# A transformer block with routed experts: the later weights loaded unit by unit, five expert buffers in place of four, and the experts' programs written out

**Profile.** The page is one execution under the profiler, slowest core; times in us unless marked ns, Lnnn a source line. Parts: engine busy times, 40 slices in busy tenths (PEclk is TensorE's granted clock), DMA queues, the critical chain, the costliest instruction groups (busy, mean ns, idle before and its releaser), DMA issues.

```text
span 1383.3 us, 35913 instructions
## 1 busy us (share of the span) xinstructions
PE 1329.8 (96%) x14937; PEld 646.0 (47%) x14937; DVE 874.8 (63%) x1017; ACT 656.1 (47%) x1297; POOL 213.5 (15%) x382
## 2 busy tenths in 40 slices
PE   8999959999999999999999999999999999999997
PEld 4544424444444444444443424444445777776542
DVE  3588848888888888888888805467662111111265
ACT  2326747777777777777777872121111111111000
POOL 1112400000000000000000331400001344333100
PEclk9999979999999999999999999999999999999999
DMA  5432551111111111111111325440105999999741
GB/s 187 138 96 78 178 166 39 46 29 27 46 39 46 29 28 46 39 46 29 27 50 60 93 78 172 164 162 0 63 0 175 291 339 331 336 342 344 209 185 60
DMA packets 97454, 166.39 MB, mean 120 GB/s; under 512 B 12208, under 2 KB 37936, under 8 KB 97328
## 3 DMA queue, kind: packets, MB, share of 16 engines
q1 hardware_dynamic: 85040, 138.97, 31.2%
q0 software_dynamic: 5760, 12.98, 4.0%
q10 hardware_dynamic: 6528, 12.58, 2.4%
HBM read 124.13 MB, written 39.98 MB: 119 GB/s over the span
## 4 chain that ended last, share of the span: by engine, by line
PE 86%; SPq 3%; DVE 3%; ACT 3%; issue 2%; DMA 2%; POOL 0%; DVEq 0%; POOLq 0%; ACTq 0%
PE pair L816 16%; PE pair L833 14%; PE pair L774 14%; PE pair L1560 10%; PE pair L1302 9%; PE pair L1573 6%; PE pair L1657 5%; PE pair L995 4%; PE pair L521 4%; ACT probs L915 2%; PE pair L1547 1%; SPq L673 1%; ACT o_sb L905 1%; PE pair L502 1%; PE pair L1288 1%
## 5 line engine op out<-in xcount | busy, mean ns | idle before, releaser
L891 DVE TENSOR_REDUCE rowmax<-pair 128x1 f32<-128x1024 f32 x512 | 603.2, 1218 | 88.9 <-PE pair L774 78.0
L915 ACT ACTIVATE probs<-pair 128x512 f32<-128x512 f32 x1024 | 535.6, 603 | 168.0 <-PE pair L833 166.7
L833 PE MATMUL pair<-Qa,Ka 99*32 99x512 bf16 x4096 | 407.6, 381 | 16.6 <-DMA Qa<-max_split 16.0
L774 PE MATMUL pair<-Ka,Qa 96*32 96x512 bf16 x3904 | 392.6, 381 | 0.2 <-DVE rowmax L891 0.2
L816 PE MATMUL pair<-probs,V_unit 128*32 128x512 f32 x2048 | 267.3, 595 | 5.7 <-ACT probs L915 3.2
L833 PEld LDWEIGHTS pair<-Qa,Ka 99*32 99x32 bf16 x4096 | 116.8, 97 | 175.5 <-ACT probs L915 76.8
L774 PEld LDWEIGHTS pair<-Ka,Qa 96*32 96x32 bf16 x3904 | 111.2, 97 | 176.7 <-DVE rowmax L891 82.1
L1302 PE MATMUL pair<-x1T,wsgu 128*128 128x512 f32 x320 | 144.0, 603 | 2.1 <-DVE s_hid L1390 2.1
L1560 PEld LDWEIGHTS pair<-xgT,wgu 128*64 128x64 f32 x3072 | 127.9, 137 | 26.8 <-issue 25.3
L1560 PE MATMUL pair<-xgT,wgu 128*64 128x96 f32 x3072 | 133.8, 247 | 2.7 <-issue 1.3
L1604 ACT ACTIVATE e_sig<-pair 128x192 f32<-128x192 f32 x32 | 10.6, 330 | 198.5 <-PE pair L1560 198.5
(11 more groups left out here) (165 smaller groups left out, 841.4 us busy)
## 6 DMA issues: line engine op xcount, KB each, us to landing
wgu<-in_L_ffn_w_gate_up SPq DMA_DIRECT2D x32, 1408.0 KB, 15.8
wd<-in_L_ffn_w_down SPq DMA_DIRECT2D x32, 512.0 KB
o_raw<-o_sb SPq DMA_DIRECT2D x32, 256.0 KB, 2.1
q_parts<-qk_split SPq DMA_DIRECT2D x48, 128.0 KB
Qa<-q_parts SPq DMA_DIRECT2D x32, 192.0 KB
Qa<-q_parts SPq DMA_DIRECT2D x32, 128.0 KB
total<-zero_part SPq DMA_DIRECT2D x1, 4096.0 KB, 18.2
num<-o_raw SPq DMA_DIRECT2D x16, 256.0 KB
```

Of the source, the lines that this page charges most:

```text
L774: mm = nc.tensor.matmul(pair[n % 2][c:c + 32, half * 512:(half + 1) * 512], Qa[buf][0:KR, qb, h, qt * P + c:qt * P + c + 32], Ka[buf][0:KR ...
L833: mm = nc.tensor.matmul(bank(4 + (buf + n) % 3)[c:c + 32, :], Ka[buf][0:KM, kt * P + c:kt * P + c + 32], Qa[buf][0:KM, qb, h, :], start=Tr ...
L891: nc.vector.tensor_reduce(rowmax[qb][:, n:n + 1], tile[:], AX.X, ALU.max).then_inc(s_reduced, 1)
L915: nc.scalar.activation(probs[s % 2][:, h, :], bank(4 + (buf + n) % 3), ACT.Exp).then_inc(exp_done, 1)
```

**Starting point.**

| what | value |
|---|---|
| median of three runs | 1392.08 us (1387.51 to 1394.39) |
| the profiled execution | 1385.02 us, span 1383.3 us |
| TensorE matmul busy | 1329.8 us, 96% |
| VectorE, ScalarE, GpSimd busy | 63%, 47%, 15% |
| chain that ended last | PE 86%, SyncE's queue 3%, DVE 3%, ACT 3%, issue 2%, DMA 2% |
| HBM | 124.13 MB read, 39.98 MB written, 119 GB/s over the span |
| TensorE's wait on the score matmul L833 | 16.6 us, mostly for Qa from max_split |
| program fetches (queue q8, kind instruction) | 101 packets, 1.65 MB |

**Task.**

```python
scores = einsum("bhqd,bhkd->bhqk", q, k) / sqrt(16);  probs = softmax(scores)
x = layernorm(x + einsum("bhqk,bhkd->bhqd", probs, v) @ Wo + bo)
logits = x @ gate_w.T                      # 32 experts in 8 groups; the 3 best groups are kept
topk_w, topk_idx = top_k(softmax(where(group_keep, logits, 0)), 6);  topk_w *= 16
xb  = x gathered by expert, 96 slots each (later tokens are dropped)
g, u = split(einsum("ech,ehf->ecf", xb, w_gate_up))       # f = 2 x 352
yb  = einsum("eci,eih->ech", silu(g) * u, w_down)
out = sum of topk_w * yb over each token's slots
gs, us = split(x @ ws_gate_up);  out += (silu(gs) * us) @ ws_down     # shared expert, 704 wide
x = layernorm(x + out)
```

**Patch.** The later weights are issued one load at a time at the end of units 1 to 8, and the zeroing of `total1` in four quarters in units 9 to 12; SyncE's attention program has no loop any more. Everything of an expert has five buffers, and each engine's program for the 32 experts is written out. What alternates between two copies (banks, `xgT`, `e_sig`, `e_hid`, `total`, `scattered`) now goes by the expert's parity. The rows of experts 0 and 1 are turned into banks 4 and 5 ahead of the last shared gate and up product, which takes bank 7, and are copied ahead of its SiLU; the first expert's gate and up product no longer waits for the last shared product's elementwise part. In the last stage the 64-row end of tile 14 runs ahead of tile 15's matmuls, and not paired with tile 15's.

```diff
@@ -65,7 +65,7 @@
 FP, FR = 2, 4
 EPS = 1e-5
 ROOM = 2048
-GR = 4
+GR = 5
 QB = 4
 
 
@@ -195,7 +195,7 @@
         wgu += [sb("wgu1", [P, HC, 2 * I], F32, st4)]
         wd += [sb("wd1", [P, len(FT), H], F32, st4)]
         xg = [sb(f"xg{k}", [C, H], F32, st4) for k in range(GR)]
-        sb("x1T_rest", [P, 25 * P], F32, st4)
+        sb("x1T_rest", [P, 21 * P], F32, st4)
         s_hid = [sb(f"s_hid{blk}", [P, NSF if blk > 0 else NSF - HID_FIRST, BLK], F32, st4) for blk in range(NBLK)]
         st4.close()
         st2.close()
@@ -207,6 +207,7 @@
         e_sig = [sb(f"e_sig{k}", [P, len(FT), C], F32, st6) for k in range(2)]
         e_hid = [sb(f"e_hid{k}", [P, len(FT), C], F32, st6) for k in range(2)]
         e_out = [sb(f"e_out{k}", [C, H], F32, st6) for k in range(GR)]
+        late_wd = sb("wd4", [P, len(FT), H], F32, st6)
         st6.close()
 
         st7 = ExitStack()
@@ -215,6 +216,8 @@
         wd += [sb("wd2", [P, len(FT), H], F32, st7)]
         wgu += [sb("wgu3", [P, HC, 2 * I], F32, st7)]
         wd += [sb("wd3", [P, len(FT), H], F32, st7)]
+        wgu += [sb("wgu4", [P, HC, 2 * I], F32, st7)]
+        wd += [late_wd]
         st7.close()
 
 
@@ -352,6 +355,8 @@
             return hid_first[:, f, :] if f < HID_FIRST else s_hid[0][:, f - HID_FIRST, :]
 
         def gate_bank(blk, f):
+            if blk == NBLK - 1 and f == NSF - 1:
+                return bank(7)
             return bank(6) if blk == 0 and f < AHEAD else bank(f % 2)
 
         def up_bank(blk, f):
@@ -675,24 +680,31 @@
                              o_sb[qb][:]).then_inc(o_stored[qb], 16)
 
 
-            def clear_total():
-                sp.wait_ge(spare_zero, 1)
-                sp.dma_start(total[1][0:T, :].rearrange("(p r) (a n) -> p (r a) n", p=P, a=2),
-                             zero_part[:].rearrange("p (a n) -> p a n", a=1).broadcast_to([P, 2 * T // P, H // 2]))\
-                    .then_inc(zero_stored, 16)
-
-            def load_later_weights():
-                sp.dma_start(Wo_sb[:], Wo.rearrange("(c p) n -> p c n", p=P)).then_inc(w2_loaded, 16)
-                sp.dma_start(bo_bc[:], bo.rearrange("(a n) -> a n", a=1).broadcast_to([P, H])).then_inc(w2_loaded, 16)
+            def load_later(u):
+
                 full = SI // P
-                for col, off, n in ((0, 0, full * P), (full * P, SI, full * P), (2 * full * P, full * P, TAIL),
-                                    (2 * full * P + TAIL, SI + full * P, TAIL)):
+                if u == 1:
+                    sp.dma_start(Wo_sb[:], Wo.rearrange("(c p) n -> p c n", p=P)).then_inc(w2_loaded, 16)
+                if 2 <= u <= 5:
+                    col, off, n = ((0, 0, full * P), (full * P, SI, full * P), (2 * full * P, full * P, TAIL),
+                                   (2 * full * P + TAIL, SI + full * P, TAIL))[u - 2]
                     sp.dma_start(wsgu[:, :, col:col + n],
                                  ws_gate_up[:, off:off + n].rearrange("(c p) n -> p c n", p=P)).then_inc(w2_loaded, 16)
-                sp.dma_start(wsd[:, 0:full, :],
-                             ws_down[0:full * P, :].rearrange("(c p) n -> p c n", p=P)).then_inc(w2_loaded, 16)
-                for row in (0, TAIL):
+                if u == 5:
+                    sp.dma_start(bo_bc[:], bo.rearrange("(a n) -> a n", a=1).broadcast_to([P, H])).then_inc(w2_loaded, 16)
+                if u == 6:
+                    sp.dma_start(wsd[:, 0:full, :],
+                                 ws_down[0:full * P, :].rearrange("(c p) n -> p c n", p=P)).then_inc(w2_loaded, 16)
+                if 7 <= u <= 8:
+                    row = (u - 7) * TAIL
                     sp.dma_start(wsd[row:row + TAIL, full, :], ws_down[full * P:SI, :]).then_inc(w2_loaded, 16)
+                if 9 <= u <= 12:
+                    rows = slice((u - 9) * T // 4, (u - 8) * T // 4)
+                    if u == 9:
+                        sp.wait_ge(spare_zero, 1)
+                    sp.dma_start(total[1][rows, :].rearrange("(p r) (a n) -> p (r a) n", p=P, a=2),
+                                 zero_part[:].rearrange("p (a n) -> p a n", a=1).broadcast_to([P, 2 * T // P // 4, H // 2]))\
+                        .then_inc(zero_stored, 16)
 
             def emit(u, buf, _):
                 first = known(u, 0)
@@ -713,16 +725,15 @@
                 store_o(u, 0)
                 if not known(u, UNITS - 1):
                     max_to_rows(sp, u + 1, 0, (buf + 1) % 3)
-                if first:
-                    load_later_weights()
-                    clear_total()
+                load_later(u)
                 if known(u, UNITS - 3):
                     store_inv(sp, 0)
                     load_mix(sp, 0, 0, range(0, 2))
                 if known(u, UNITS - 2):
                     load_mix(sp, 0, 1, range(0, 2))
 
-            by_units(sp, emit)
+            for u in range(UNITS):
+                emit(u, u % 3, u // 3)
             store_o(UNITS - 1, 1)
 
         def attend_pool(pool):
@@ -1275,10 +1286,14 @@
             sp.wait_ge(table_done, E // GE)
             sp.wait_ge(hot_ready, E)
             sp.wait_ge(spare_stored, 32)
-            sp.wait_ge(zero_stored, 16)
+            sp.wait_ge(zero_stored, 64)
             for k in range(2, GR):
                 load_wgu(sp, k, k)
-                load_wd(sp, k, k)
+                if k < GR - 1:
+                    load_wd(sp, k, k)
+
+            sp.wait_ge(s_gate, NSF * NBLK)
+            load_wd(sp, GR - 1, GR - 1)
 
...
@@ -1309,6 +1324,10 @@
             for blk in range(NBLK):
                 for f in range(AHEAD if blk == 0 else 0, NSF):
                     step = NSF * blk + f
+                    if step == NSF * NBLK - 1:
+                        for e in range(2):
+                            turn_rows(pe, e, e, 0, 4 + e)
+                        pe.wait_ge(table_kept, 1)
                     gate_up(pe, blk, f, lambda: tables_tensor(pe, HALVES * blk + 2 * f))
                     if step == AHEAD + 1:
                         route_tensor(pe)
@@ -1377,6 +1396,9 @@
             for blk in range(NBLK):
                 for f in range(NSF):
                     for half in range(HALVES * blk + 2 * f, HALVES * blk + min(2 * f + 2, HALVES)):
+                        if half == HALVES * NBLK - 1:
+                            for e in range(2):
+                                copy_rows(act, e, e, 4 + e)
                         if half == HALVES * blk + 2 * f and (blk > 0 or f > AHEAD):
                             shared_silu(act, blk, f)
                         if half in PARTS_AT:
@@ -1438,7 +1460,7 @@
 
             for k in range(2):
                 dve.wait_ge(x1_stored[k], 32 * (NB + 1))
-            for k in range(GR):
+            for k in range(GR - 1):
                 nc.vector.memset(wd[k][64:96, 2, :], 0.0).then_inc(gap_clear, 1)
...
@@ -1457,14 +1479,8 @@
 
         def by_rounds(eng, emit):
 
-            rounds = E // GR
-            for k in range(GR):
-                emit(k, k, 0)
-            with eng.Fori(1, rounds - 1) as r:
-                for k in range(GR):
-                    emit(GR * r + k, k, r)
-            for k in range(GR):
-                emit(E - GR + k, k, rounds - 1)
+            for e in range(E):
+                emit(e, e % GR, e // GR)
 
         def experts_sync(sp):
             def emit(e, k, r):
@@ -1477,9 +1493,9 @@
 
             by_rounds(sp, emit)
 
-        def adds(k, r):
-
-            return GR // 2 * r + k // 2 + 1
+        def adds(e):
+
+            return e // 2 + 1
...
@@ -1531,46 +1547,50 @@
                 gather(e, e)
                 columns(e, e, 0)
             pool.wait_ge(spare_stored, 32)
-            pool.wait_ge(zero_stored, 16)
+            pool.wait_ge(zero_stored, 64)
             by_rounds(pool, emit)
 
+        def turn_rows(pe, e, k, r, out):
+            pe.wait_ge(gathered[k], 16 * (r + 1))
+            if not known(e, 0):
+                pe.wait_ge(xgT_ready, e)
+            for c in range(HC):
+                last = nc.tensor.transpose(bank(out)[:, c * C:(c + 1) * C], xg[k][:, c * P:(c + 1) * P], ident[0:C, 0:C])
+            last.then_inc(xg_turned, 1)
+
         def experts_tensor(pe):
...
@@ experts_tensor and experts_scalar @@
         def experts_tensor(pe):
-            pe.wait_ge(s_hidden, NSF * NBLK + 2)
-            pe.wait_ge(table_kept, 1)
+            pe.wait_ge(s_hidden, NSF * NBLK + 1)
...
-            turn(0, 0, 0)
             up(0, 0, 0)
-            turn(1, 1, 0)
             by_rounds(pe, emit)
+
+        def copy_rows(act, e, k, out):
+            act.wait_ge(xg_turned, e + 1)
+            if not known(e, 0, 1):
+                act.wait_ge(e_up, e - 1)
+            nc.scalar.activation(xgT[e % 2][:], bank(out)[:, 0:HC * C].rearrange("p (c n) -> p c n", c=HC), ACT.Copy)\
+              .then_inc(xgT_ready, 1)
...
@@ finish_tensor @@
 
         def finish_tensor(pe):
             pe.wait_ge(s_evens, NBLK)
+
+            def down_tail(t):
```

(13 more changed lines are left out.)

**Outcome.** The kernel now needs 1.5% less time.

| kernel | median | lowest to highest |
|---|---|---|
| before, 4 runs | 1392.1 us | 1387.51 to 1394.39 |
| after, 4 runs | 1371.01 us | 1367.8 to 1372.12 |

The ratio is 0.9849, with a 95% interval of 0.9818 to 0.988: 21.1 us faster. The profiled execution of after took 1372.11 us.

A forecast was written before the change was run, and what follows sets the result against it. The prediction took TensorE to hold the kernel before the experts, except at one attention wait, with TensorE and DMA nearly full in the experts' stage. Gains of 16.5, 2, 1.5 and 3 us made 23 of 1392: 1369 us, range 1361 to 1378.

The forecast's parts named there:

- The main cause: Attention: row maxima stand behind 9 MB of later weights and zeroes on SyncE's queue; one load per unit wins about 16.5 us.
- The handover: Last shared matmuls to first expert: turning rows ahead saves 2.9 us and a 0.6 us copy; counted as 2 us.
- The experts: Experts' stage, TensorE busy 228.87 of 231 us: a fifth buffer wins at most 2.1 us, counted as 1.5.
- the fetch of instructions beside a full DMA: Written-out experts' programs: no work changes; this fetch is what they might cost; no amount subtracted in the sum.
- the way to a slower kernel: Written-out experts double some 28 us of issue, late gathered rows eat other gains: about 1403 us; slower given 0.03.
- The fifth buffer: Experts' stage, DMA engines at 0.98: a fifth buffer wins at most 2.1 us, counted as 1.5.
- The end: Last two tiles: VectorE's last tile starts 3.5 us earlier, less some tenths for unpaired tails; counted as 3 us.

**Why the prediction was right in its time, and wrong about the experts.**

**The main cause: the later weights no longer stand ahead of the row maxima.** Before, 9.5 MB of weights and zeroes (the prediction's 9 was a little low) were issued in unit 0 of attention, and the rows of maxima that TensorE needed next went out behind them on SyncE's queue; three half-units took 82.19 us in place of 64.86. With the loads spread one per unit they take 64.86. The spread alone, put into the kernel before, gave 1370.71 us, and the changed kernel 1371.01; the changed kernel with the burst put back took 1388.35, 17.3 us more. The prediction took back 16.5 us here, from the same pace of half-units, and was right. Of the 17.3 us, 16.0 were TensorE's wait; the rest fits the clock, granted at 0.80 (in part the lower of its levels, 1.2 GHz) in the 43 us from 182 that hold the end of the wait, and at 1.00 from 184.74 after. The hold-up is seen in the issue: an output store behind the burst needed 12.06 us to issue, and the rows of maxima came after it. The Trainium skill, in "DMA: Bandwidth & Descriptors", section "Queues, rings and completion order", says that each DMA engine takes up the descriptors of a ring in order; no run here shows that order by itself.

By medians the spread alone brought 21.1 us (1391.85 to 1370.71), 4 more than the trace shows at that place. Before ranges over 11 us in 13 runs (1386.97 to 1398.31); what makes its slower runs slower was not caught in a profile and stays open.

**The handover: sized at 2 us, measured at 1.0.** The prediction counted on 2.9 us between the last shared matmuls and the first expert, and on 0.6 at the second, with the doubt that the rows might not be gathered so early. The doubt decided it. Turning the rows ahead only moved the wait: the gathers of the first two experts were issued at 1032.79 and 1035.05, the second landed at 1042.12, and the last shared matmuls waited for them. The first expert starts 20.53 us after the product that begins the last step, 20.52 before. The 1.0 us comes from the second expert's rows, which are ready.

**The experts: forecast 1.5 us won, measured 8.25 us lost in the trace.** This is the step that failed: the cost of writing out the programs, named as "the fetch of instructions beside a full DMA", stood in the sum at zero, and the way to a slower kernel that counted it priced it at 28 us, too high. The runs put a price on it. With four buffers and loops the kernel took 1368.43 us, with four buffers and everything written out 1375.34: 6.9 us. With TensorE's program alone written out, timed apart from these two, it took 1377.16. The stretch from the first down product to the shared one goes from 224.4 us to 231.57 and 232.1, and the program fetches in 210 us of it from 7 to 23.

The 8.25 us are not all the price of the programs. With the spread alone, and the experts as before, the stretch took 225.09 us, 3.3 more than before; with the burst put back into the changed kernel it took 225.55, 4.5 less than in the changed kernel itself. Traces of the same experts' code differ by that much, and why stays open. Over eight traces it is 221.8 to 225.1 us where TensorE's experts run in a loop, and 225.6 to 232.1 where they are written out.

TensorE itself shows the cost as a wait ahead of gate and up products: in the changed kernel from about 1200 on. These are lines of its chain there, and of SyncE's queue:

```profile
1205.86 2.58 PE pair L1593 x6
1208.44 1.14 issue
1209.58 4.18 PE pair L1578 x96
...
1216.81 1.86 issue
1218.67 4.18 PE pair L1578 x96
...
1225.91 1.47 issue
1227.38 4.18 PE pair L1578 x96
```

```profile
1199.86 0.58 SPq L1472 DMA_DIRECT2D wgu<-in_L_ffn_w_gate_up  x1
1200.49 3.58 SPq L1476 DMA_DIRECT2D wd<-in_L_ffn_w_down  x1
1204.11 3.19 SPq L1477 DMA_DIRECT2D wd<-in_L_ffn_w_down  x1
...
1207.98 0.42 SPq L1472 DMA_DIRECT2D wgu<-in_L_ffn_w_gate_up  x1
```

Counted back from the last load and the last product, the load issued at 1199.86 feeds the product that starts at 1218.67, and the one at 1207.98 that at 1227.38. That second load took 19.3 us to land, at 1227.28, and its product starts 0.1 us later. So do others: loads that landed at 1201.11, 1209.44, 1241.91 and 1250.09 have their products at 1201.20, 1209.58, 1242.03 and 1250.21. These waits are for the weights, whatever the name "issue" suggests, and not for TensorE's own program.

The loads set the pace there, with the DMA engines full (share 1.06 from 1200 to 1260). In the kernel with four buffers and loops it is the same: from about 1160 on its products, too, start as their loads land (1160.30 and 1160.37). What differs is the pace. Four of the eight kernels run TensorE's experts in a loop: the one before, it with the spread alone, the one with four buffers and loops, and the one with only the other engines' programs written out. Once products start so, an expert takes 7.4 to 7.5 us in these four and 7.7 to 8.3 in the others, where TensorE's own work is 7.17. From 1140 to 1270 the DMA engines move 335 to 338 GB/s in these four, beside 0 to 2 program fetches, and 320 to 326 in the others, beside 14. That the fetches slow the loads is inferred from this; no run changed the fetches alone.

How 16 fetches can cost 7 us is only estimated. By their share, 0.8% of 16 engines over 210 us for 23 packets, one takes some 1.2 us of one engine; 16 more take 19 us of one engine, 1.2 us if spread over all sixteen. A load is done when its last part lands, so a cost between the two points to fetches that fall on few of the engines; no view here shows which. The Trainium skill, in "Runtime: NRT & Kernel Launch", section "Instruction fetch mechanics", says that programs come in blocks of 16 KiB, that the cost of crossing from one to the next is mostly hidden, and that kernels prefer full unrolling where possible. The size agrees (1.92 MB in 117 packets); for the rest the measurement decides: beside full DMA engines the loop was 6.9 us faster.

**The fifth buffer: 1.5 us forecast, 1.5 to 4.3 measured, and hidden behind the cost above.** With the programs written out, five buffers took 1371.01 us and four, timed apart from them, 1375.34: 4.3 us by the medians. In the traces the experts' stretch is 1.5 us shorter with five (230.05 for 231.57). So it pays back part of what the writing out costs. Five buffers in loops were not tried.

**The end: 3 us forecast, 2.3 measured.** The last tile's addition follows its matmuls 3.5 us sooner, as the prediction said, and the unpaired ends of the tiles give 1.3 us back (79.8 us of matmuls against 78.5).

So the main step was right by its mechanism, but that 1371.01 us lies so near the forecast of 1369 is luck: in the sum the loss at the experts stood against 4 us more than the trace explains at the burst.

**What to carry to other kernels.**

A queue that feeds the critical engine in program order should carry nothing large ahead of a small row that is needed next: put bulk loads behind it, one per step. Where a stage keeps the DMA engines full, count program fetches among the traffic, and try the densest engine's program in a loop before writing it out. Moving a consumer earlier wins only as much as its data is ready: look at when the gather lands first.

**What was not expected.**

Writing out the experts' programs cost 6.9 us with four buffers, although it adds only 0.27 MB to 69 MB of the stage; by the traces it is TensorE's program that costs. And a wait that the profile names "issue" was one for a DMA: products began about 0.1 us after their weights had landed, 17 to 19 us after these loads were issued.
